# A graph layer on one core: three scratch gathers ahead of the first gathers of h

### Which function is being tuned?

```python
h = jnp.maximum(_layernorm(x, axis=-1), 0.0)      # x: 6250 x 64
msg = relu(h[src] + edge_attr)                    # 206250 edges, sorted by dst
agg = segment_sum(msg, dst, num_segments=6250)
z = relu((h + agg) @ W1 + b1)
out = x + z @ W2 + b2
```

### Which lines change?

The tile, its semaphore, the three gathers and the two waits that belong to them are taken out.

```diff
-WARM_ROWS = (P, P - 1, P // 2)
...
-        warm = sb("warm", [P, len(WARM_ROWS), D])
...
-        warmed = sem("warmed")
...
             nc.gpsimd.tensor_scalar(key_h[:, :], quot_k[1], -ROUND, None, ALU.add).then_inc(keys_made, 1)
 
-            pool.wait_ge(iota_made, 3)
-            for i, n in enumerate(WARM_ROWS):
-                nc.gpsimd.indirect_dma_start(
-                    out=warm[0:n, i, :], out_offset=None, in_=x_rows.rearrange("p a b d -> (p a b) d"),
-                    in_offset=bass.IndirectOffsetOnAxis(ap=iota_p[0:n, 0:1], axis=0),
-                ).then_inc(warmed, 16)
-
             pool.wait_ge(first_idx_loaded, 16)
             pool.wait_ge(h_stored, 16 * N_GROUPS)
...
                 for u in range(SLOTS):
                     gather_chunk(t, u)
-            pool.wait_ge(warmed, 16 * len(WARM_ROWS))
```

### What does the profiler show before the change?

One profiled execution on the slowest core, in us unless ns is written; L12 is line 12 of the kernel. 1 busy time (PEld: TensorE's weight loads), 2 busy tenths in 40 slices (PEclk: granted clock), 3 DMA queues, 4 the chain that ended last, 5 costly groups with the idle time before them and its releaser, 6 DMA issues.

```text
span 1438.7 us, 20981 instructions
## 1 busy us (share of the span) xinstructions
PE 1393.8 (97%) x7617; PEld 708.2 (49%) x7617; DVE 1219.8 (85%) x1876; ACT 1070.0 (74%) x1180; POOL 1078.7 (75%) x1138
## 2 busy tenths in 40 slices
PE   4988999999999999999999999999999999999995
PEld 2544555555555555555555555555555454454542
DVE  7788988888888888888888888888888888888887
ACT  7976777777777777777777777777777777777770
POOL 7777777777777777777777777777777777777774
PEclk9999999999999999999999999999999999999997
DMA  7223233233232332332323323223232332322321
GB/s 234 57 56 90 64 85 92 61 92 83 67 92 65 88 90 60 92 90 63 92 69 82 92 60 92 77 73 92 61 92 61 88 92 61 91 69 81 92 53 24
DMA packets 62040, 115.73 MB, mean 80 GB/s; under 512 B 21960, under 2 KB 27864, under 8 KB 61936
## 3 DMA queue, kind: packets, MB, share of 16 engines
q1 hardware_dynamic: 25008, 75.60, 16.4%
q0 software_dynamic: 35920, 36.73, 12.9%
q10 hardware_dynamic: 1008, 2.06, 0.4%
HBM read 110.95 MB, written 3.34 MB: 79 GB/s over the span
## 4 chain that ended last, share of the span: by engine, by line
PE 67%; POOL 19%; issue 7%; DVE 4%; ACT 1%; DMA 1%; DVEq 0%; ACTq 0%; POOLq 0%
PE ps_cand L1128 63%; POOL gath L350 19%; PE ps L379 1%; PE ps_cand L1107 1%; DVE parts L933 1%; PE ps L411 1%; DMA gath<-h_table,idx_all 1%; ACT keyhot L673 1%; PE ps L404 0%; DVE gath L895 0%; DMA xh<-x_rows 0%; DVE picked L889 0%; ACT agg L644 0%; DVE ends L943 0%; DVE ps_edge L926 0%
## 5 line engine op out<-in xcount | busy, mean ns | idle before, releaser
L350 POOL DMA_INDIRECT gath<-h_table,idx_all x1116 | 1062.0, 952 | 340.0 <-issue 324.1
L1128 PE MATMUL ps_cand<-table_hi,keyhot 128*128 128x448 f16 x3444 | 1217.8, 354 | 9.5 <-ACT keyhot L680 4.7
L1128 PE MATMUL ps_cand<-table_lo,keyhot 128*128 128x448 f16 x3444 | 1216.6, 353 | 0.0
L673 ACT ACTIVATE keyhot<-key_pair,key_bias 128x512 f16<-128x512 f16 x861 | 540.3, 709 | 231.1 <-PE ps_cand L1128 231.0
L1128 PEld LDWEIGHTS ps_cand<-table_hi,keyhot 128*128 128x128 f16 x3444 | 337.4, 98 | 343.4 <-issue 23.3
L1128 PEld LDWEIGHTS ps_cand<-table_lo,keyhot 128*128 128x128 f16 x3444 | 337.7, 98 | 305.0 <-issue 2.6
L680 ACT ACTIVATE keyhot<-keyhot,hot_bias 128x3584 f16<-128x3584 f16 x123 | 402.0, 3268 | 0.1
L889 DVE TENSOR_TENSOR picked<-ps_cand,cand_mask 128x448 f32<-128x448 f32 x496 | 304.8, 614 | 8.0 <-PE ps_cand L1128 4.2
L895 DVE TENSOR_REDUCE gath<-picked 128x64 f32<-128x448 f32 x496 | 303.4, 612 | 4.4
L926 DVE TENSOR_TENSOR ps_edge<-gath,ps_edge 128x832 f32<-128x832 f32 x123 | 126.5, 1028 | 143.2 <-DMA gath<-h_table,idx_all 73.7
L933 DVE SCALAR_TENSOR_TENSOR parts<-ps_edge,side 128x832 f32<-128x832 f32 x246 | 239.1, 1013 | 0.0
(11 more groups left out here) (86 smaller groups left out, 160.9 us busy)
## 6 DMA issues: line engine op xcount, KB each, us to landing
edge_pair<-edges_t SPq DMA_DIRECT2D x62, 832.0 KB
gath<-h_table,idx_all POOLq DMA_INDIRECT x1116
key_pair<-key_table SPq DMA_DIRECT2D x61, 256.0 KB, 3.6
h_table<-xh SPq DMA_DIRECT2D x7, 224.0 KB, 2.7
part_x<-x_t SPq DMA_DIRECT2D x29, 48.0 KB
out<-part_out SPq DMA_DIRECT2D x29, 48.0 KB
xh<-x_rows ACTq DMA_DIRECT2D x4, 224.0 KB, 5.0
dst_i<-dst_t ACTq DMA_DIRECT2D x1, 806.0 KB, 9.8
```

What stands on the lines that cost most here:

```text
L350: nc.gpsimd.indirect_dma_start(out=gath[u][:, r, :], out_offset=None, in_=h_table, in_offset=bass.IndirectOffsetOnAxis(ap=idx[:, r:r + 1], ...
L673: last = nc.scalar.activation(keyhot[u % 2][:, a, 0:n], key[u][:, P * PE_MAX - n:], ACT.Abs, bias=key_bias[:, a:a + 1])
L1128: last = nc.tensor.matmul(bank[:, 0:D * CAND], keyhot[u % 2][:, a, i * P:(i + 1) * P], half[:, a, :, :].rearrange("p d b -> p (d b)"), sta ...
```

### What were the times without the change?

| what | value |
|---|---|
| time, median of 3 runs | 1440.82 us (1440.21 to 1442.79) |
| the profiled execution | 1440.87 us, span 1438.7 us |
| busy: TensorE, VectorE, ScalarE, GpSimd | 97%, 85%, 74%, 75% |
| GpSimd, 1116 gathers of h (L350) | 1062.0 us busy, 952 ns each; 340.0 us idle just before them |
| last gather of h starts, lands | 1423.47 us, 1425.97 us |
| TensorE, start of chunk 10, and of chunk 14 | 149.40 us, 193.64 us |
| VectorE, comparison of the first keys (L775) | 18.45 to 21.94 us |
| mean granted clock of TensorE | 0.987 |

### Did it help?

About level: a run takes 0.18% more time than it did.

| | before | after |
|---|---|---|
| time, median of 38 runs each | 1440.22 us (1439.08 to 1442.79) | 1442.86 us (1441.63 to 1444.24) |
| the profiled execution | 1440.87 us, span 1438.7 us | 1442.4 us, span 1440.3 us |
| second gather of h starts | 24.68 us | 27.34 us |
| last gather of h starts | 1423.47 us | 1425.21 us |

The ratio is 1.0018, with a 95% interval of 1.0013 to 1.0023: a little slower, by 2.6 us of medians.

The account below looks back on a forecast made before the run. The prediction took GpSimd's gather stream to set the end: 2.5 us from an earlier start less 0.9 us inherited gives 1.6 us, so 1440.8 - 1.6 = 1439.2 us, with 1436.5 to 1444.5 us in 8 cases of 10.

Parts of the forecast that it names:

- GpSimd's gather stream sets the end: Whole run: 1116 gathers in one stream, 1062.0 us busy and 340.0 us between, then a fixed tail.
- TensorE stays ahead, with some 8 us of slack: Chunk 12's gathers, near 161 us, wait only for chunk 10's candidates, first ready near 152 us; the slack grows.
- the first gather could start near 20.3 us: Start of the stream: the first true gather waits until h is stored, 2.5 us sooner than 22.84 us.
- The first true gathers inherit about 0.9 us: Start of the stream: part of the removed gathers' extra time passes to the first gathers of h, leaving 1.6 us net.
- The strongest way to the slower side: Later gathers: shifted in the descriptor queue, 1116 at 5 ns more add 5.6 us, giving 1445 us; slower by over 0.2%: 0.23.

### Why the prediction missed

The main cause of the measured 2.6 us: with the scratch gathers gone, the first gather of h starts (20.87 us) after 4.10 us of idle time and 0.30 us after VectorE has begun six back-to-back table instructions with two SBUF inputs each, and it does not end until 1.36 us after the last of them. It takes 6.16 us instead of about 1. Making VectorE begin these six (the table stretch) only after the first gather cut it to 1.17 us and the time to 1438.89 us, though GpSimd had idled 4.39 us before it; with VectorE idle the first gather took 1.17 us too. With the other DMA traffic held back instead, it still took 5.79 us.

- **That GpSimd's gather stream sets the end, and that whatever moves its start moves the end: right.** Behind the first gather no trace has a gap of over 0.31 us. Across eight kernels the second gather started between 22.59 and 32.02 us and the last between 1421.18 and 1430.17 us, in nearly the same order, and from there the span went on for 15.0 to 15.2 us each time.
- **That TensorE stays ahead, with some 8 us of slack: right as far as tried.** With the second gather up to 2.1 us sooner than before (22.59 against 24.68) no gather waited longer for it. The size was not tried; in the trace before, the first gather of chunk 12 starts at 164.12 us, not near 161, which makes the slack there some 12 us.
- **That the first gather could start near 20.3 us, when the stores of h have landed: nearly right.** It started at 20.87 us, so the gain of the start was 1.97 us and not 2.5.
- **"The first true gathers inherit about 0.9 us": the step that failed.** The first gather was stretched by 5.2 us (6.16 against 0.94). The prediction took the excess of the two long scratch gathers to be the price either of GpSimd's first gathers or of VectorE's key comparison beside them, and let the first gathers of h inherit 0.9 us of it. A scratch gather at 2.00 us, truly the first, took 1.14 us, so a first-gather price of more than about 0.2 us was not there. The meeting with the key comparison is real, and cost VectorE 1.5 us (3.48 us for its seven instructions against 1.93), but the prediction did not ask what VectorE would do once relieved of it: start its table stretch sooner, just ahead of the gather. The sum as measured is -1.97 us for the start, + 4.63 us for the longer gather (6.16 - 1.53): + 2.66 us at the second gather, of which 1.1 us come back as the next four gathers are no longer stretched.
- **The strongest way to the slower side, a shift of the later gathers in the descriptor queue by 5 ns each: right in its sign, wrong in its mechanism.** The mean gather rose from 952 to 955 ns, but the first gather alone accounts for more than that; the other 1115 fell from 951.1 to 950.2 ns.

The Trainium skill has a rule that bears on this. Its page "SBUF — State Buffer", section "Who interferes with whom", says that a VectorE instruction with two SBUF inputs contends with a GpSimd instruction that reads SBUF, and that the issue order decides who is blocked. Here a gather reads its indices from SBUF, and the traces agree on who is held up: 6.16 us when VectorE came first, and 0.96 or 1.17 us when the gather did. The rule and the timelines named the meeting that the prediction left out, but not its size. One of the six instructions takes 0.91 us; a gather held only to the end of the one that was running (21.48 us) would have ended near 22.4 us and left the change a gain, as an estimate. The slower side came from a hold over all six, and that the runs had to show.

What is not settled: the two profiled executions differ by 1.5 us (1440.87 and 1442.4) and their last gathers by 1.74, of the 2.6 us between the medians; the former profiled run was 0.65 us above its median and the latter 0.46 below its own. Why the gather is held for the whole stretch was not shown. Gathers of an unbroken stream that started inside the same stretch took 0.94 to 1.53 us, which fits with waiting for the end of the one VectorE instruction then running: the one of 0.94 us began (22.88 us) just as the second of the six took over (22.96 us). In all four kernels with the long gather GpSimd had idled 2.3 to 4.9 us before it, against 0.2 to 0.3 us before each of the others, so the idle time is what sets them apart; but no run changed it alone, and none had one in between. Nor is it told apart whether the hold ends with the sixth instruction or with the cast of 0.41 us that follows at once: a gather of 0.94 us that ends 1.14 to 1.36 us after the sixth was let go 0.2 to 0.4 us after it, if it was let go whole.

### What carries over to other kernels?

Before taking filler work (here the scratch gathers) off an engine, look at what the neighbour engine does in the stretch into which the next instruction will now fall, and at what the neighbour itself was held up by: removing a contender moves both sides. For a gather on GpSimd, order it ahead of back-to-back VectorE instructions with two SBUF inputs, by a wait on VectorE, which needs no scratch gather and here did as well as the best number of them (1438.89 us against 1438.48 with two); and test a supposed first-use price by running the instruction alone early, as the scratch gather at 2.00 us did here.

### What did the runs show of the hardware?

- The first indirect gather of a run took 1.14 us when it ran at 2.00 us, and 1.17 us at 30.55 us with VectorE idle, against 0.94 us for a steady one.
- A gather that started after 2.3 to 4.9 us of idle time inside six back-to-back VectorE instructions with two SBUF inputs took 5.20 to 6.16 us in four kernels, and ended 1.14 to 1.36 us after the last of them, for starts from 20.87 to 21.59 us. A gather of an unbroken stream that started inside the six took 0.94 to 1.53 us. The six took 5.07 to 5.14 us with or without a gather beside them.
- VectorE is held up too: seven 128x512 f16 comparisons with one tensor input took 1.93 us alone, and 3.48 and 3.52 us beside a gather, which itself took 2.56 us.
